# Attention with a gated feed-forward block: softmax sums of full key quads added on VectorE instead of multiplied by ones on TensorE

## The edit

In the groups with g of 2 and 3 the full quads no longer get a product with ones. VectorE adds the two halves of the first full quad in `pt` into a float32 tile `acc` of 128x1024, and adds both halves of each later full quad to it. After the last full quad it folds `acc` to 512 columns and splits it into a bfloat16 value and a bfloat16 remainder (`hilo`). TensorE multiplies both with the ones matrix into `sms`, onto the sums of the diagonal quad, which stay on TensorE; this is issued behind the scores of quad 1 of the next head. A slot of `pt` is now also held until VectorE has added it. In all groups the copy out of PSUM goes away: ScalarE takes the logarithm from `sms` itself, for g of 2 and 3 at quad 1 of the next head, where it was quad 0. The normalisation of a head moves from quad 1 to quad 2 of the next head in these groups.

```diff
+VSUM_G = 2
+def vector_summed(g, i):
+    return g >= VSUM_G and i < g
...
-        ssb = at("ssb", 160, [128, 2 * 512], F32)
+        acc = at("acc", 160, [128, 1024], F32)
+        hilo = at("hilo", 200, [128, 2 * 1024], BF16)
...
+                    if vector_summed(g, i):
+                        mm.then_inc(eQ, 1)
+                        return
+                    first = i == g if g >= VSUM_G else i == 0
+                    if first:
+                        if x == 0:
+                            tensor.wait_ge(dV, 63)
+                        else:
+                            tensor.wait_ge(eSc, x)
+                    for c in range(4):
...
+                        mm = tensor.matmul(
+                            sms[:, n0:512], onesm, pt[:, off:off + 512 - n0],
+                            start=(first and c == 0),
+                            stop=(i == g and c == 3 and g < VSUM_G))
                     mm.then_inc(eQ, 1)
+
+                def vector_sums(p, h):
+                    x = 16 * p + h
+                    tensor.wait_ge(eHl, vector_heads_before(p, h) + 1)
+                    for w in range(2):
+                        mm = tensor.matmul(
+                            sms[:, :], onesm,
+                            hilo[:, (x % 2) * 1024 + w * 512:(x % 2) * 1024 + (w + 1) * 512],
+                            start=False, stop=(w == 1))
+                    mm.then_inc(eSm, 1)
...
                             scores(p, h, i, k)
+                            if unsummed is not None:
+                                vector_sums(*unsummed)
+                                unsummed = None
                             if pending is not None:
                                 weighted_values(*pending)
+                                if (pending[2] == group_of(pending[0])
+                                        and group_of(pending[0]) >= VSUM_G):
+                                    unsummed = pending[:2]
...
-                    scalar.wait_ge(eSc, x + 1)
+                    p, h = x // 16, x % 16
+                    if group_of(p) >= VSUM_G:
+                        scalar.wait_ge(eSm, vector_heads_before(p, h) + 1)
+                    else:
+                        scalar.wait_ge(eQ, quads_before(p, h + 1))
                     if x >= 2:
                         scalar.wait_ge(eNo, x - 1)
-                    scalar.activation(rcp[:, so:so + 512], ssb[:, so:so + 512], AF.Ln)
+                    scalar.activation(rcp[:, so:so + 512], sms[:, :], AF.Ln).then_inc(eSc, 1)
...
                                 if k >= 3:
                                     scalar.wait_ge(eQ, k - 2)
+                                    n = vector_read(k - 3)
+                                    if n is not None and a == 0:
+                                        scalar.wait_ge(eAc, n + 1)
...
-                            if last is not None and i == 0:
+                            if last is not None and i == (1 if g >= VSUM_G else 0):
                                 log_sum(last)
...
-                    vector.tensor_copy(ssb[:, so:so + 512], sms[:, :]).then_inc(eSc, 1)
+                def add_quad(k, i):
+                    po = (k % 3) * 2048
+                    if i == 0:
+                        vector.wait_ge(eEx, 2 * k + 2)
+                        vector.tensor_tensor(acc[:, :], pt[:, po:po + 1024],
+                                             pt[:, po + 1024:po + 2048],
+                                             ALU.add).then_inc(eAc, 1)
+                        return
+                    for a in range(2):
+                        vector.wait_ge(eEx, 2 * k + a + 1)
+                        vector.drain()
+                        v = vector.tensor_tensor(
+                            acc[:, :], acc[:, :],
+                            pt[:, po + a * 1024:po + (a + 1) * 1024], ALU.add)
+                    v.then_inc(eAc, 1)
+
+                def split_sum(p, h):
...
+                    vector.drain()
+                    vector.tensor_tensor(acc[:, 0:512], acc[:, 0:512], acc[:, 512:1024], ALU.add)
+                    if n >= 2:
+                        vector.wait_ge(eSm, n - 1)
+                    vector.drain()
+                    vector.tensor_copy(hilo[:, ho:ho + 512], acc[:, 0:512])
+                    vector.drain()
+                    vector.tensor_tensor(hilo[:, ho + 512:ho + 1024], acc[:, 0:512],
+                                         hilo[:, ho:ho + 512], ALU.subtract).then_inc(eHl, 1)
...
-                            if last is not None and i == 0:
-                                evacuate(last)
+                            if vector_summed(g, i):
+                                add_quad(k, i)
+                            if g >= VSUM_G and i == g - 1:
+                                split_sum(p, h)
                             if i == g:
...
-                            if last is not None and i == min(1, g):
+                            if last is not None and i == min(g, VSUM_G):
                                 normalise(last)
```

More of the change, by code:

```diff
@@ L57, in quads_before, with vector_quads_before, vector_heads_before, vector_read @@
     return 16 * sum(group_of(pp) + 1 for pp in range(p)) + h * (group_of(p) + 1)
+def vector_summed(g, i):
+    return g >= VSUM_G and i < g
+def vector_quads_before(p, h):
+    return sum(16 * group_of(pp) for pp in range(p) if group_of(pp) >= VSUM_G) + (
+        h * group_of(p) if group_of(p) >= VSUM_G else 0)
+def vector_heads_before(p, h):
+    return sum(16 for pp in range(p) if group_of(pp) >= VSUM_G) + (
+        h if group_of(p) >= VSUM_G else 0)
+def vector_read(k):
+    for p in range(NG):
+        n = 16 * (group_of(p) + 1)
+        if k < n:
+            h, i = divmod(k, group_of(p) + 1)
+            return vector_quads_before(p, h) + i if vector_summed(group_of(p), i) else None
+        k -= n
 def fill_range(p, q):
@@ L208, in build_program @@
         eSc = sem("eSc"); eRc = sem("eRc"); eNo = sem("eNo")
+        eSm = sem("eSm"); eAc = sem("eAc"); eHl = sem("eHl")
         oC = sem("oC"); oL = [sem(f"oL{i}") for i in range(NOS)]; oW = sem("oW"); oT = sem("oT"); oV = sem("oV"); oY = sem("oY")
@@ L672, in weighted_values @@
                     slot = (k % 3) * 2048
-                    for which in range(2):
-                        if i == 0 and which == 0:
+                    for c in range(4):
+                        if i == 0 and c == 0:
                             if x < 2:
@@ L678, in weighted_values @@
                                 tensor.wait_ge(eNo, x - 1)
-                        if i == 0 and which == 1:
-                            if x == 0:
-                                tensor.wait_ge(dV, 63)
-                            else:
[L683 to L699, removed]
@@ L700, in weighted_values @@
-                    mm.then_inc(eQ, 1)
+                        if c % 2 == 0:
+                            if i == g:
+                                tensor.wait_ge(eTr, 2 * x + c // 2 + 1)
+                            else:
+                                tensor.wait_ge(eEx, 2 * k + c // 2 + 1)
+                        n0 = 128 * c if i == g else 0
+                        off = slot + ((0, 512, 1024, 1280)[c] if i == g else 512 * c)
+                        j = 4 * i + c
+                        mm = tensor.matmul(
+                            ops[:, (x % 2) * 512 + n0:(x % 2 + 1) * 512],
+                            vsb[:, j * 512 + kv * 128:j * 512 + (kv + 1) * 128],
+                            pt[:, off:off + 512 - n0],
+                            start=(j == 0), stop=(j == 4 * g + 3))
@@ L740, in _ @@
                 weighted_values(*pending)
+                vector_sums(NG - 1, NH - 1)
                 for e in range(4):
@@ L1077, in _ @@
                             downs_b[:, e * 512:(e + 1) * 512], ALU.mult).then_inc(dV, 1)
[L1079 to L1084, removed]
-                    vector.tensor_copy(ssb[:, so:so + 512], sms[:, :]).then_inc(eSc, 1)
+                def add_quad(k, i):
[14 more added lines that the diff above has]
+                def split_sum(p, h):
+                    x = 16 * p + h
+                    n = vector_heads_before(p, h)
+                    ho = (x % 2) * 1024
+                    vector.drain()
[7 more added lines that the diff above has]
+                                         hilo[:, ho:ho + 512], ALU.subtract).then_inc(eHl, 1)
                 def normalise(x):
```

## The program it belongs to

```python
xn = layernorm(x)
q, k = rope(rmsnorm(xn @ Wq.T)), rope(rmsnorm(xn @ Wk.T))   # 16 heads, 4 key/value heads of 128
v = xn @ Wv.T
bias = graph_scale * (Rq @ Rk.T)        # 12 heads of rank 32, 4 of them symmetrised, 4 heads without
scores = q @ k.T / sqrt(128) + bias     # causal mask
s = (softmax(scores) @ v) @ Wo.T
h = silu((xn @ gate_w.T) * gate_s) * ((xn @ up_w.T) * up_s)
y = x + s * silu((h @ down_w.T) * down_s)
```

## Baseline

| Quantity | Value |
| --- | --- |
| Median of 3 runs | 3024.91 us (3024.22 to 3428.96) |
| Span of the profiled execution, slowest core | 3024.7 us |
| Spans of the 8 cores | 3019.7 to 3024.7 us |
| TensorE busy | 2959.1 us, 98% |
| VectorE busy | 707.1 us, 23% |
| ScalarE busy | 743.4 us, 25% |
| TensorE busy from 2500 to 2950 us of the span | 49.83 to 50.00 of every 50 us |
| VectorE busy in the same stretches | 10.66 to 30.01 of every 50 us |

### Its profile

One profiled execution on the slowest core, in us unless ns is written; L12 is line 12 of the kernel. 1 busy time (PEld: TensorE's weight loads), 2 busy tenths in 40 slices (PEclk: granted clock), 3 DMA queues, 4 the chain that ended last, 5 costly groups with the idle time before them and its releaser, 6 DMA issues.

```text
span 3024.7 us, 36435 instructions; the slowest of 8 cores (3019.7 to 3024.7 us)
## 1 busy us (share of the span) xinstructions
PE 2959.1 (98%) x14312; PEld 1341.9 (44%) x14312; DVE 707.1 (23%) x874; ACT 743.4 (25%) x845; POOL 197.5 (7%) x378
## 2 busy tenths in 40 slices
PE   6899999999999999999999999999999899999999
PEld 3444444444444444444444444444444344444444
DVE  6477774110101000000101010100000245222223
ACT  3345551100000000000100000000000665566661
POOL 0000000000000000000000000000000000000000
PEclk9999999999999999999999999999999999999999
DMA  8632334555555544555544444447654448334227
GB/s 236 143 67 60 67 63 98 89 90 98 90 90 91 91 77 77 91 91 91 91 77 77 76 71 81 76 76 159 124 91 76 132 113 235 105 116 112 81 74 214
DMA packets 131597, 306.70 MB, mean 101 GB/s; under 512 B 21736, under 2 KB 62824, under 8 KB 128616
## 3 DMA queue, kind: packets, MB, share of 16 engines
q0 software_dynamic: 52064, 196.11, 36.7%
q1 hardware_dynamic: 66968, 99.35, 11.0%
q10 hardware_dynamic: 12400, 8.92, 1.2%
HBM read 424.90 MB, written 50.33 MB: 157 GB/s over the span
## 4 chain that ended last, share of the span: by engine, by line
PE 95%; DMA 2%; ACT 1%; DVE 1%; issue 1%; DVEq 1%; ACTq 0%; POOL 0%; SPq 0%; POOLq 0%
PE f_ps L590 40%; PE d_ps L618 20%; PE u_ps L558 12%; PE w_ps L711 5%; PE sc L660 4%; PE o_ps L693 4%; PE sm_ps L693 4%; PE fin L711 2%; DMA sp_v<-vst 1%; ACT pt L913 1%; PE sc L653 1%; PE u_rot L543 1%; PE sc L645 1%; DVE st_ln L944 1%; DVEq L947 1%
## 5 line engine op out<-in xcount | busy, mean ns | idle before, releaser
L590 PE MATMUL f_ps<-xn,ring 128*128 128x512 bf16 x5632 | 1216.2, 379 | 0.0
L590 PEld LDWEIGHTS f_ps<-xn,ring 128*128 128x128 bf16 x5632 | 551.1, 98 | 664.5
L618 PE MATMUL d_ps<-ring,hfm 128*128 128x512 bf16 x2816 | 608.1, 379 | 0.0
L618 PEld LDWEIGHTS d_ps<-ring,hfm 128*128 128x128 bf16 x2816 | 275.5, 98 | 332.2
L558 PE MATMUL u_ps<-xn,ring 128*128 128x512 bf16 x1664 | 380.5, 379 | 0.0
L1065 DVE SCALAR_TENSOR_TENSOR hfm<-f_ps,c_f,sg 128x1024 bf16<-128x1024 f32 x88 | 113.0, 1284 | 1086.5 <-PE f_ps L590 1084.5
L869 ACT ACTIVATE sg<-f_ps,c_f 128x1024 f32<-128x1024 f32 x88 | 98.0, 1114 | 1085.9 <-PE f_ps L590 1085.9
L913 ACT ACTIVATE pt<-sc,st_bneg 128x1024 bf16<-128x1024 f32 (+1 forms) x320 | 298.1, 982 | 192.1 <-PE sc L660 192.0
L558 PEld LDWEIGHTS u_ps<-xn,ring 128*128 128x128 bf16 x1664 | 162.8, 98 | 196.3
L711 PE MATMUL w_ps<-oring,ob 128*128 128x512 bf16 x768 | 186.8, 379 | 0.7 <-DVE ob L1094 0.7
L881 ACT ACTIVATE gout<-dtmp 128x512 bf16<-128x512 f32 x64 | 40.1, 630 | 582.4 <-DVE dtmp L1074 582.4
(11 more groups left out here) (78 smaller groups left out, 1308.2 us busy)
## 6 DMA issues: line engine op xcount, KB each, us to landing
ring<-wg POOLq DMA_DIRECT2D x88, 512.0 KB, 5.1
ring<-wu POOLq DMA_DIRECT2D x88, 512.0 KB, 5.1
ring<-wd POOLq DMA_DIRECT2D x88, 512.0 KB, 5.1
oring<-sp_o POOLq DMA_DIRECT2D x64, 512.0 KB, 6.0
xt<-x SPq DMA_DIRECT2D x16, 1024.0 KB, 7.7
xw<-x SPq DMA_DIRECT2D x64, 256.0 KB, 4.6
y<-xw SPq DMA_DIRECT2D x64, 256.0 KB, 3.7
ring<-wq POOLq DMA_DIRECT2D x16, 512.0 KB, 5.7
```

Of the source, the lines that this page charges most:

```text
L590: mm = tensor.matmul(fps[:, po + q * 512:po + (q + 1) * 512], ring_ap(fb + 2 * ic + which, ec * 128, 128), xn[:, ec * S + half * 1024 + q ...
L618: mm = tensor.matmul(dps[:, t * 512:(t + 1) * 512], hfm[:, ic * 1024 + t * 128:ic * 1024 + (t + 1) * 128], ring_ap(pc, i * 512, 512), star ...
```

## Timing with the edit

Change in run time: -1.0%.

The changed kernel takes 2993.8 us (2993.6 to 2994.0), against 3024.7 us (3024.2 to 3024.9) for the kernel before: a ratio of 0.9898, 95% interval 0.9882 to 0.9913, 31 us less. With most kernels of this document some executions ran with the cores of one die, or of both, at a lower TensorE clock; they are left out of all times and ratios from here on.

A forecast was written before the change was run, and what follows sets the result against it. The prediction took TensorE to set the time in the third and fourth query groups, with an ideal of 55 us less. Its terms, 30 + 21 - 16 + 3, made 38 us less: 2987 us, range 2966 to 3010.

The forecast's parts named there:

- "No change beyond 2%": Whole kernel: within 2% of the time before, chance 0.89; faster by over 2% 0.08, slower by over 2% 0.03.
- The ideal of 55 us: TensorE, last two query groups: 80 full quads lose 0.86 us each, 69 us; 32 heads gain two matmuls, 14 us.
- The floor from the loop of scores and exponentials: Group with three full quads: scores wait for the previous quad's exponentials, so an iteration stops shrinking at about 3.3 us.
- the three terms without the mask: Three-full-quad group, per head: floored iteration yields 0.58 us, the one taking two new matmuls 0.43, the diagonal 0.86; together 1.87.
- The group with two full quads: There more projection work covers the score loop: 1.3 us less per head, 21 us in all.
- The group with three full quads: Last group: 1.87 us less per head, 30 us; the late mask in VectorE's queue loses some 1 us per head, 16.
- The vanished copy of the sum: First two groups: the copy that disappears may return 3 us.
- The strongest way to slower: Last group: mixed float32 and bfloat16 adds of 2 us or more, five per head, make VectorE the limit; near 3050 us.
- the 7 us between 38 and 31: Whole kernel: the forecast gain was 38 us, the sum 30 + 21 - 16 + 3.

## Afterwards

### Why the prediction was right, and where its terms were off

The main cause: TensorE sets the time in the last two query groups, and the change takes 256 matmuls of 512 columns, about 55 us, off it. With the logarithm from PSUM alone, and all sums left on TensorE, the kernel took 0.9996 of the time before, so the sums carry the whole gain. Only 31 of the 55 us arrived, mainly because TensorE waits for VectorE in the last group: 10.3 us idle, or 12.8 us counted from the start times of its matmuls, for the mask of the diagonal quad, which stands in VectorE's queue behind the fold, the split and the normalisation. With the mask and the emptying of the projection's PSUM tile moved ahead of the split, the same operations took 2989.1 to 2990.8 us, and those waits were gone; with scores that also wait for the exponentials only half by half it was 2984.0 to 2985.9 us.

- The range. Forecast 2987 us between 2966 and 3010, measured 2993.8. "No change beyond 2%" with a gain of about 1% was right.
- The ideal of 55 us (69 removed, 14 added) stands: 14312 matmuls became 14056.
- The floor from the loop of scores and exponentials: an iteration was to stop shrinking at about 3.3 us. In the changed kernel scores start at 2803.64 and the next at 2806.99, 3.35 us, after a wait of 0.26 us for the exponentials. The step held. In such a head, with bias, the three terms without the mask were forecast as 0.58, 0.43 and 0.86 us less and came as 0.54, 0.44 and 0.87.
- The group with two full quads was to give 21 us and gave 17.6 (183.9 to 166.3 us). Its heads shrank by 1.20 to 1.24 us (one by 0.97), near the 1.3 forecast; the rest is its first head, which became 0.6 us longer, with 1.9 us of waiting for the normalisation of the last head of the group before.
- The group with three full quads was to give 30 less 16 us, 14, and gave 13.5 (232.3 to 218.8 us on the core whose stages are told here; 12.2 to 13.7 over all eight). The mechanism, the mask late behind two adds, the split and the normalisation, was the right one: from the end of the first exponential at about 2805.8 to the first masked half at about 2811.3 it took 5.5 us, forecast 6. The size was off: one microsecond was put on every head. Most heads with bias matmuls (four to eleven) wait 0.47 us and shrank by about 1.3 us, better than the 0.87 forecast; heads one to three, the longest (15.42 us before), shrank by 1.6 to 1.8. Heads without bias reach the mask sooner, wait up to 1.14 us for it and 0.46 us for exponentials, and shrank by only 0.3 us in two of them (13.05 to 12.74) and 0.6 in one. The first head grew by 0.7 us, waiting for the normalisation of the head before, and the last from 14.13 to 16.66 us, with 2.1 us of waiting for the mask. Errors of opposite sign cancelled: that 13.5 is so near to 14 is luck.
- The vanished copy of the sum was to return 3 us in the first two groups. It returned 0.8 us, in group 0; group 1 varies by more than that from core to core in either kernel (98.0 to 99.5 us before). These 2.2 us, and 1.9 us of the first head in the group with two full quads (1.3 less was forecast, 0.6 more came), are about 4 of the 7 us between 38 and 31.
- The strongest way to slower, an add of mixed types that takes 2 us or more, did not come: the add took 1.225 us. Its price of 3050 us came from no sum: with adds of 2 us, VectorE's operations in a head of the last group would take about 14.4 us by estimate (10 for the five adds, 4.4 for the others as measured), 230 us for 16 heads, where the group took 232.3 us before.
- What the prediction left out is that moving one result of VectorE forward moves another back. With only the mask moved ahead of the split the kernel took 3014.6 to 3015.5 us: TensorE then waited 18.3 us in the last group for the projection's PSUM tile to be read. That the scores wait half by half did nothing in the order of the changed kernel (the wait for the mask grew from 10.3 to 13.6 us) but took 3.9 us from the last group once VectorE's order was mended. With the normalisation queued last it became late in its turn: heads without bias in the group with two full quads took 9.83 us instead of 9.26.
- Open: some 15 of the 55 us are still missing in the best kernel, 14 of them in the last two groups on core 3 (208.0 and 167.2 us, where the full gain would leave 197.8 and 163.2). The idle times that the profile lists for TensorE in the last group sum to 6.7 us. Counted from start times, TensorE waits there 4.1 us for the normalisation (half of it once, at the start of the group), 3.8 for exponentials ahead of scores, 2.8 for the last head's sum and 1.3 for the bfloat16 remainder; in the group with two full quads, 3.7 for the normalisation, 1.5 for exponentials and 1.3 for the remainder. In the kernel before the change, the waits for exponentials were 2.0 us in either group. No run removed these. Nor was a second PSUM tile for the projection tried, which would take one of the deadlines away.

The Trainium skill, on its page "Perfetto Trace Analysis", section "Optimization Strategies", advises to optimise the engines that keep the matmul engine waiting. The traces here agree for the 10.3 us of the mask, and add that VectorE was busy for 171 of 225 us there (2700 to 2925 us): its order of work was the fault, before its load.

### What to carry to other kernels

When work moves from the limiting engine to a free one, list what the limiting engine waits for from the free one in each iteration, with the time at which it wants it, and queue the new work behind all of it; a result that nobody waits for soon goes last. Size such a wait for each kind of iteration, since the short ones (here heads without bias) meet it hardest. A wait that is removed ahead of a later one pays only after the later one is gone.

### What was not expected of the hardware

The split's cast from float32 to bfloat16, 128x512, took 427 ns, where float32 `TENSOR_TENSOR` operations of the same width took 692. The adds took the same time whether both inputs were bfloat16 or one was float32. From the changed kernel's lines by shape, in group 3 (count, busy us, mean ns, idle):

```profile
L1153 DVE TENSOR_TENSOR acc<-acc,pt 128x1024 f32<-128x1024 f32 x64 | 78.4, 1226 | 41.8 <-ACT pt L976 39.4
...
L1146 DVE TENSOR_TENSOR acc<-pt 128x1024 f32<-128x1024 bf16 x16 | 19.6, 1223 | 4.3 <-ACT pt L976 3.7
...
L1163 DVE TENSOR_TENSOR acc<-acc 128x512 f32<-128x512 f32 x16 | 11.1, 692 | 1.5
...
L1167 DVE CAST hilo<-acc 128x512 bf16<-128x512 f32 x16 | 6.8, 427 | 1.2
```

The Trainium skill, on its page "VectorE: DVE Perf Modes", section "What auto-detection actually checks", says that a one-source operation between SBUF tensors can run in a mode of twice the rate, while a `tensor_tensor` gets there only if every tensor is 16-bit. The trace agrees with both. The 512 more columns of a 1024-wide add cost 531 ns (1223 less 692), and the cast of 512 columns lies half of that, 265 ns, below the 692 of a float32 operation. An add with bfloat16 inputs and a float32 output was no faster than one with a float32 input: 1223 against 1226 ns. The mask, bfloat16 throughout, took 292 ns for 256 columns in the kernel before, where 692 less 265 would make 427.
